# Attention steps over two heads of each of two key groups, with one output bank for two steps

### Which function is being tuned?

```python
xn = _layernorm(x)                              # x: (16, 512, 128)
q = (xn @ w_q).reshape(B, S, 16, 8)
k = (xn @ w_k).reshape(B, S, 4, 8)
v = (xn @ w_v).reshape(B, S, 4, 8)
q, k = rope(rms_norm(q)), rope(rms_norm(k))
k, v = repeat(k, 4, axis=2), repeat(v, 4, axis=2)
scores = tanh(einsum('bqhd,bkhd->bhqk', q, k) / sqrt(8) / 50) * 50
probs = softmax(where(causal, scores, -inf))
y = einsum('bhqk,bkhd->bqhd', probs, v).reshape(B, S, 128) @ w_o
# experts: h = relu(xn @ W1[e] + b1[e]); o = h @ W2[e] + b2[e], weighted over the top 2
return x + y + layer_norm(xn + experts, gamma, beta)
```

### What does the change do?

A step `g = 2s + p` takes heads of two neighbouring key groups, two of each. The columns of `w_q` are reordered on GpSimd after their load, and the rows of `w_o` by eight loads instead of one. The parity of a head then stands for its key group, and the second pairing of keys falls away. The values of the first step of a pair lie in the lower 16 of each head's 32 columns, those of the second in the upper 16, and both steps add into one output bank, which is copied, transposed and normalised once for two steps.

```diff
-W_LOADS = 10
+W_LOADS = 17
+V_AT = 16
...
-        k_rows = sb("k_rows", [P, T, KV + 1, TERMS, HD], bf16)
+        k_rows = sb("k_rows", [P, T, KV, TERMS, HD], bf16)
...
-        kT = [sb(f"kT{i}", [P, KV, SEQ], bf16) for i in range(2)]
-        v_aug = [sb(f"v_aug{i}", [P, T, KV, 32]) for i in range(2)]
+        kT = [sb(f"kT{i}", [P, KV // 2, SEQ], bf16) for i in range(2)]
+        v_aug = [sb(f"v_aug{i}", [P, T, 2, 2, 32]) for i in range(2)]
...
-                    weights(((w_qkv[:, 0:HEADS * HD], w_q), (w_qkv[:, HEADS * HD:QK], w_k), (w_qkv[:, QK:QKV], w_v)))
+                    weights(((w_q_rows, w_q), (w_qkv[:, HEADS * HD:QK], w_k), (w_qkv[:, QK:QKV], w_v)))
...
+                    heads = w_o.rearrange("(p a s v d) c -> s v a p d c", p=2, a=2, s=2, v=2)
+                    weights([(w_out[2 * HD * n:2 * HD * (n + 1), :], heads[n // 4, n // 2 % 2, n % 2]) for n in range(HEADS // 2)])
...
+            pool.wait_ge(w_loaded, 16 * W_LOADS)
+            for s in range(2):
+                for p in range(2):
+                    at = (2 * s + p) * REP * HD
+                    nc.gpsimd.tensor_copy(w_qkv[:, at:at + REP * HD].rearrange("k (v a d) -> k v a d", v=2, a=2),
+                                          w_q_rows.rearrange("k (p a s v d) -> k p s v a d", p=2, a=2, s=2, v=2)[:, p, s])\
+                        .then_inc(w_ordered, 1)
...
-                    last = nc.tensor.matmul(dst[:, at:at + cols], kT[par][rows, (g - head % 2) % KV, i * P:(i + 1) * P],
+                    last = nc.tensor.matmul(dst[:, at:at + cols], kT[par][rows, g % 2, i * P:(i + 1) * P],
...
-                    if n >= 1:
-                        pe.wait_ge(y_free, n)
+                    if g % 2 == 0 and n >= 2:
+                        pe.wait_ge(y_free, n // 2)
...
-                        last = nc.tensor.matmul(ps_y[32 * h:32 * h + 32, i * P:SEQ], v_aug[b % 2][:, i, g, :],
-                                                probs[g % 2][:, at:at + SEQ - P * i], start=(i == 0), stop=(i == T - 1),
+                        last = nc.tensor.matmul(ps_y[32 * h:32 * h + 32, i * P:SEQ], v_aug[b % 2][:, i, g % 2, h % 2, :],
+                                                probs[g % 2][:, at:at + SEQ - P * i], start=(i == 0 and g % 2 == 0), stop=(i == T - 1 and g % 2 == 1),
...
-                    pe.wait_ge(w_loaded, 16 * W_LOADS)
+                    pe.wait_ge(w_ordered, KV)
...
-                V.tensor_copy(v_aug[b % 2][:, 2 * half:2 * half + 2, :, 0:HD],
-                              bank[:, :, QK:QKV].rearrange("p u (g d) -> p u g d", g=KV)).then_inc(free, 1)
+                for p in range(2):
+                    at, own = QK + 2 * HD * p, V_AT * p
+                    last = V.tensor_copy(v_aug[b % 2][:, 2 * half:2 * half + 2, p, :, own:own + HD],
+                                         bank[:, :, at:at + 2 * HD].rearrange("p u (a d) -> p u a d", a=2))
+                last.then_inc(free, 1)
...
-                    for g0, g1 in ((0, KV), (KV, KV + 1)):
-                        V.tensor_copy(k_rows[:, :, g0:g1, n:TERMS:3, :],
-                                      part[:, :, HEADS + g0 % KV:HEADS + g0 % KV + g1 - g0, :].unsqueeze(3)
-                                      .broadcast_to([P, T, g1 - g0, c, HD])).then_inc(rows_ready, 1)
+                    V.tensor_copy(k_rows[:, :, :, n:TERMS:3, :],
+                                  part[:, :, HEADS:HEADS + KV, :].unsqueeze(3).broadcast_to([P, T, KV, c, HD])).then_inc(rows_ready, 1)
...
-                V.tensor_copy(y_raw[g % 2][:, :], ps_y[:, :]).then_inc(y_free, 1)
+                V.tensor_copy(y_raw[g // 2][:, :], ps_y[:, :]).then_inc(y_free, 1)
...
-                    if a[2] == 1:
+                    if a[2] == 1 and a[1] % 2 == 1:
                         take_y(a[0], a[1])
```

More of the change, by code:

```diff
@@ L71, in opening @@
             out += [("x_norm", k + 2)]
-    return out + [("k_transpose", 0, 0), ("k_transpose", 0, 1)] + [("q_transpose", 0, t) for t in range(T)]
+    return out + [("k_transpose", 0)] + [("q_transpose", 0, t) for t in range(T)]
 def router_extras():
@@ L101, in s @@
         return ("scores", b, g, k)
-    return ((("normalise_x", b + 1), s(0), s(1), "slot", ("y_transpose", b - 1, 2), s(2), "slot", ("exp", b, 0, 0),
+    return ((("normalise_x", b + 1), s(0), s(1), "slot", s(2), "slot", ("exp", b, 0, 0),
              ("x_transpose", b + 1), s(3), ("pv", b - 1, 3, 0), "slot", s(4), ("pv", b - 1, 3, 1), "slot", ("exp", b, 0, 1),
              ("qkv", b + 1, 0), ("qkv", b + 1, 1), "slot"),
-            (("qk_rms", b + 1, 0), s(0), s(1), "slot", ("y_transpose", b - 1, 3), ("qk_rms", b + 1, 1), s(2), "slot",
+            (("qk_rms", b + 1, 0), s(0), s(1), "slot", ("y_transpose", b - 1, 1), ("qk_rms", b + 1, 1), s(2), "slot",
              ("qk_rms", b + 1, 2), ("exp", b, 1, 0), s(3), ("qk_rms", b + 1, 3), "slot", ("pv", b, 0, 0), s(4), "slot",
@@ L109, in attention_step @@
             (("split", b + 1, 0), s(0), s(1), "slot", ("y_tok", b - 1), s(2), ("split", b + 1, 1), "slot", ("exp", b, 2, 0),
-             s(3), ("split", b + 1, 2), "slot", ("y_transpose", b, 0), ("pv", b, 1, 0), s(4), "slot", ("split", b + 1, 3),
+             s(3), ("split", b + 1, 2), "slot", ("pv", b, 1, 0), s(4), "slot", ("split", b + 1, 3),
              ("exp", b, 2, 1), ("out_proj", b - 1), ("pv", b, 1, 1), "slot"),
-            (s(0), s(1), "slot", ("k_transpose", b + 1, 0), s(2), ("k_transpose", b + 1, 1), "slot", ("exp", b, 3, 0),
-             ("q_transpose", b + 1, 0), s(3), ("y_transpose", b, 1), ("q_transpose", b + 1, 1), "slot", ("pv", b, 2, 0),
+            (s(0), s(1), "slot", ("k_transpose", b + 1), s(2), "slot", ("exp", b, 3, 0),
+             ("q_transpose", b + 1, 0), s(3), ("y_transpose", b, 0), ("q_transpose", b + 1, 1), "slot", ("pv", b, 2, 0),
              ("q_transpose", b + 1, 2), s(4), "slot", ("q_transpose", b + 1, 3), ("exp", b, 3, 1), ("pv", b, 2, 1)))[g]
@@ L251, in build_program @@
         q_rows = sb("q_rows", [P, T, HEADS, TERMS, HD], bf16)
-        k_rows = sb("k_rows", [P, T, KV + 1, TERMS, HD], bf16)
+        k_rows = sb("k_rows", [P, T, KV, TERMS, HD], bf16)
         qT = [sb(f"qT{i}", [P, HEADS // 2, SEQ], bf16) for i in range(2)]
-        kT = [sb(f"kT{i}", [P, KV, SEQ], bf16) for i in range(2)]
-        v_aug = [sb(f"v_aug{i}", [P, T, KV, 32]) for i in range(2)]
+        kT = [sb(f"kT{i}", [P, KV // 2, SEQ], bf16) for i in range(2)]
+        v_aug = [sb(f"v_aug{i}", [P, T, 2, 2, 32]) for i in range(2)]
         probs = [sb(f"probs{i}", [P, SLOTS * SLOT]) for i in range(2)]
         y_raw = [sb(f"y_raw{i}", [P, SEQ]) for i in range(2)]
-        den = [sb(f"den{i}", [P, T * REP]) for i in range(2)]
+        den = [sb(f"den{i}", [P, T * REP * 2]) for i in range(2)]
         y_tok = sb("y_tok", [P, T, HEADS * HD])
@@ L317, in build_program @@
         c_ve, c_rstd, c_tmp = (cut(TILES) for _ in range(3))
+        w_q_rows = probs[0][:, 0:HEADS * HD]
         zero_rows = probs[1][:, 0:ZERO_ROWS * DW]
@@ L328, in build_program @@
         x_loaded = [sem(f"x_loaded{i}") for i in range(X_LOADS)]
-        w_loaded, consts_made = sem("w_loaded"), sem("consts_made")
+        w_loaded, w_ordered, consts_made = sem("w_loaded"), sem("w_ordered"), sem("consts_made")
         zeroed, zero_made = [sem(f"zeroed{i}") for i in range(len(PARTS))], sem("zero_made")
@@ L417, in _ @@
                              (cos2[:, :, :], rope[0].rearrange("(t p) d -> p t d", p=P)),
-                             (sin2[:, :, :], rope[1].rearrange("(t p) d -> p t d", p=P)), (w_out[:, :], w_o),
-                             (gb[:, 0, :], gamma.rearrange("(o e) -> o e", o=1).broadcast_to([P, D])),
+                             (sin2[:, :, :], rope[1].rearrange("(t p) d -> p t d", p=P)), (gb[:, 0, :], gamma.rearrange("(o e) -> o e", o=1).broadcast_to([P, D])),
                              (gb[:, 1, :], beta.rearrange("(o e) -> o e", o=1).broadcast_to([P, D]))))
+                    heads = w_o.rearrange("(p a s v d) c -> s v a p d c", p=2, a=2, s=2, v=2)
+                    weights([(w_out[2 * HD * n:2 * HD * (n + 1), :], heads[n // 4, n // 2 % 2, n % 2]) for n in range(HEADS // 2)])
             sp.wait_ge(zero_made, 2)
@@ L508, in _ @@
             for i in range(2):
-                nc.gpsimd.memset(v_aug[i][:, :, :, :], 0.0).then_inc(consts_made, 1)
+                nc.gpsimd.memset(v_aug[i][:, :, :, :, :], 0.0).then_inc(consts_made, 1)
             nc.gpsimd.iota(rev_e[:, :], pattern=[[-1, E]], base=E, channel_multiplier=0,
@@ L519, in _ @@
             for i in range(2):
-                nc.gpsimd.memset(v_aug[i][:, :, :, HD:HD + 1], 1.0).then_inc(consts_made, 1)
+                for p in range(2):
+                    at = V_AT * p + HD
+                    nc.gpsimd.memset(v_aug[i][:, :, p, :, at:at + 1], 1.0).then_inc(consts_made, 1)
             nc.gpsimd.affine_select(out=ident[:, :], in_=ident[:, :], compare_op=ALU.not_equal, fill=1.0, base=0,
@@ L524, in _ @@
```

(38 more changed lines are left out.)

### What did one profiled run look like?

One profiled execution on the slowest core, in us unless ns is written; L12 is line 12 of the kernel. 1 busy time (PEld: TensorE's weight loads), 2 busy tenths in 40 slices (PEclk: granted clock), 3 DMA queues, 4 the chain that ended last, 5 costly groups with the idle time before them and its releaser, 6 DMA issues.

```text
span 965.0 us, 22282 instructions
## 1 busy us (share of the span) xinstructions
PE 789.5 (82%) x7280; PEld 548.7 (57%) x7280; DVE 741.5 (77%) x2195; ACT 759.0 (79%) x1068; POOL 474.8 (49%) x623
## 2 busy tenths in 40 slices
PE   3557599888889689988899899989999898885773
PEld 3414266665666566756576666667676675663221
DVE  6798878878487586866968688695858779779686
ACT  3279678779788598767989898799988888687890
POOL 1047834368888853433656576464543444334230
PEclk9668799999999799989999999999999999998875
DMA  7901144345666665444666757766566677660221
GB/s 208 406 28 37 35 126 115 108 129 140 172 159 157 152 177 159 137 137 118 168 194 193 199 146 196 184 169 181 164 177 202 192 208 216 184 176 9 66 66 44
DMA packets 146402, 145.55 MB, mean 151 GB/s; under 512 B 38176, under 2 KB 101408, under 8 KB 146288
## 3 DMA queue, kind: packets, MB, share of 16 engines
q1 hardware_dynamic: 137424, 125.90, 47.3%
q0 software_dynamic: 8864, 18.24, 5.3%
HBM read 110.95 MB, written 33.11 MB: 149 GB/s over the span
## 4 chain that ended last, share of the span: by engine, by line
PE 30%; DVE 29%; POOL 15%; ACT 10%; issue 8%; SPq 4%; DMA 3%; DVEq 0%
POOL rows_in L564 9%; PE ps_y L683 6%; PE ps_hid L816 6%; PE ps_misc L804 5%; ACT probs L594 4%; POOL probs L541 4%; ACT probs L602 3%; PE ps_score L668 3%; PE ps_misc L691 2%; POOL rows_out L572 2%; ACT hT L628 2%; PE ps_misc L743 2%; DVE xn_half L1191 2%; DVE xn_half L1186 2%; PE ps_misc L798 2%
## 5 line engine op out<-in xcount | busy, mean ns | idle before, releaser
L594 ACT ACTIVATE probs<-ps_score 128x1024 f32<-128x1024 f32 x320 | 325.4, 1055 | 61.9 <-PE ps_score L668 60.6
L541 POOL TENSOR_SCALAR_AFFINE_SELECT probs<-probs 128x512 f32<-128x512 f32 (+1 forms) x320 | 184.9, 602 | 274.6 <-ACT probs L602 274.2
L602 ACT ACTIVATE probs<-probs 128x2048 f32<-128x2048 f32 (+1 forms) x128 | 302.6, 2364 | 1.5
L628 ACT ACTIVATE hT<-ps_hid,b_t 128x128 f32<-128x128 f32 x596 | 173.3, 396 | 100.9 <-PE ps_hid L816 100.7
L572 POOL DMA_INDIRECT rows_out<-o_row,xs x149 | 151.9, 1020 | 146.9 <-DVE o_row L1142 118.1
L683 PE MATMUL ps_y<-probs,v_aug 128*32 128x512 f32 (+3 forms) x2048 | 181.1, 475 | 23.0 <-POOL probs L541 23.0
L816 PE MATMUL ps_hid<-xsT,w_t 128*128 128x128 f32 x1192 | 166.5, 285 | 9.9 <-DMA b_t<-in_b1t 4.6
L804 PE MATMUL ps_misc<-w_t,hT 128*128 128x128 f32 x1192 | 164.8, 284 | 2.2 <-DVE o_row L1138 2.2
L816 PEld LDWEIGHTS ps_hid<-xsT,w_t 128*128 128x128 f32 x1192 | 152.2, 200 | 13.6 <-DMA b_t<-in_b1t 7.7
L804 PEld LDWEIGHTS ps_misc<-w_t,hT 128*128 128x128 f32 x1192 | 157.2, 204 | 3.2 <-DVE o_row L1138 2.8
L668 PE MATMUL ps_score<-qT,kT 64*128 64x512 bf16 (+3 forms) x1024 | 118.0, 312 | 37.8 <-ACT probs L594 33.7
(11 more groups left out here) (124 smaller groups left out, 932.3 us busy)
## 6 DMA issues: line engine op xcount, KB each, us to landing
w_t<-in_w1t SPq DMA_DIRECT2D x149, 256.0 KB
w_t<-in_w2t SPq DMA_DIRECT2D x149, 256.0 KB
rows_in<-probs SPq DMA_DIRECT2D x18, 580.5 KB, 8.4
xs<-rows_in SPq DMA_DIRECT2D x149, 64.5 KB, 3.0
b_t<-in_b SPq DMA_DIRECT2D x149, 64.0 KB
space<-rows_out SPq DMA_DIRECT2D x16, 512.0 KB, 5.1
x_res<-in_x SPq DMA_DIRECT2D x16, 256.0 KB, 3.7
out<-xn_half SPq DMA_DIRECT2D x16, 256.0 KB, 3.2
```

The source lines that it names most:

```text
L541: nc.gpsimd.affine_select(out=part, in_=part, compare_op=ALU.is_ge, fill=0.0, base=0, pattern=[[0, n] for n in part.shape[1:-1]] + [[1, P] ...
L594: nc.scalar.activation(probs[g % 2][:, k * SLOT:(k + 1) * SLOT], ps_score[(SLOTS * g + k) % 2][:, :], ACT.Tanh, scale=1.0 / (CAP * HD ** 0 ...
L602: nc.scalar.activation(v, v, ACT.Exp, scale=CAP).then_inc(exp_done, 1)
L628: last = nc.scalar.activation(hT[m % T_RING][:, c * P:(c + 1) * P], ps_hid[:, c * P:(c + 1) * P], ACT.Relu, bias=b1_t[m % B_RING][:, c:c + 1])
```

### How long did it take before?

| what | us |
|---|---|
| median of three runs | 970.51 |
| the profiled execution | 966.75 |
| its span | 965.0 |
| TensorE busy (matmuls) | 789.5 (82%) |
| ScalarE busy | 759.0 (79%) |
| VectorE busy | 741.5 (77%) |
| GpSimd busy | 474.8 (49%) |

### What was expected?

The prediction took TensorE and ScalarE to hold the long middle's steps in turn. Gains of 19 us (TensorE) and 9 us (VectorE) make 28 us; less the longer opening, net 24 us: 946 us, range 928 to 964 us.

### Faster or slower?

Run time went down by 2.4%.

The changed kernel takes 945.79 us (median of 4 runs, 940.21 to 949.52); the kernel before, on the same chip, 970.34 us. The ratio is 0.9756, with a 95% interval of 0.9718 to 0.9793: 24.6 us faster.

A forecast was written before the change was run, and what follows sets the result against it.

The forecast's parts named there:

- What is removed: Whole run: half the transposes and copies of attention output and keys go, 32 us of TensorE and 33 us of VectorE.
- The room is ScalarE's idle time: Long middle, 340 to 680 us: ScalarE's work is untouched; over the run it waits 100.7 us for TensorE before hidden activations.
- TensorE's share: Attention steps: about 60% of the 32 us of transposes removed from TensorE's nearly full queue counts, 19 us gained.
- VectorE's share: Attention steps: a fifth of the 43 us of copies and other work removed from VectorE counts, 9 us gained.
- The short copies: VectorE: fewer key-row copies and fewer, wider normalising instructions, less a returning second short copy of v, some 10 us less.
- The opening: Before the first projection: seven more transfers and four GpSimd reordering copies, about 5 us later, less 1 us for key preparation.
- Where the gain would lie: ScalarE's continuous stretches hide part; scatter and final combining stages do not depend on it; about 60% of TensorE's 32 us counts.
- The rival: Nearly everywhere ScalarE and the scatter set the pace, leaving only the longer opening: 975 us; chance 0.08 of slower by over 0.3%.

### Why the total was right, and which of its terms were not

**The cause.** The time was forecast at 946 us and measured at 945.79 us. The gain is mainly work taken off TensorE and VectorE in steps 26 to 57 of the 64 attention steps, where TensorE, in its fixed order, feeds ScalarE: the stretch fell from 467.57 to 446.49 us with ScalarE's work unchanged (400.62 and 400.64 us), and ScalarE's wait for TensorE's hidden activations from 58.5 to 36.5 us. With the removed transposes issued again, the whole took 958.36 us, 0.9865 of the kernel before beside it; with the removed copies made again, 962.58 us (0.9917); with both, 970.92 us (1.004), against 0.9756 for the change itself. With separate outputs for each step and keys still transposed once, it took 960.45 us (0.992): the shared output bank brings about two thirds of the gain, the single set of keys one third.

**What is removed.** Half of the output copies, key copies and their transposes were to go: measured so, 44.1 to 22.0, 21.8 to 11.0, 43.1 to 21.0 and 21.0 to 11.0 us. The Trainium skill's page "TensorE: Matmul & The Clock Gate" (Part 4: PE-mode transpose) says that a transpose's result lands in PSUM and needs a VectorE copy after it; the trace agrees, with a copy of 0.688 us for every output or key set. So a set of transposes taken away is work taken from two engines.

**The room is ScalarE's idle time.** Right from step 26 on. The forecast read it from 340 to 680 us, a stretch that mixes steps without any gain with those that carry it.

**TensorE's share, 60% of 32 us removed, 19 us.** Too large: issued again, the transposes took back 1.1% of the time before, 10.6 us, give or take some 7 us by the intervals of the two ratios. The 32 us were too large already, as durations in the rows overlap: TensorE's busy time fell by 17.4 us (789.5 to 772.1). In the run with the transposes issued again, the second four of an output set start 0.43 to 0.50 us after the first four in 30 of the 32 sets, where four durations of 0.29 us would be 1.2 us.

**VectorE's share, a fifth of 43 us, 9 us.** Too small: made again, the copies took back 1.6%, 15.6 us, give or take some 5 us. Part of it may be the duplicates' own, since the trace of that run loses only 6.1 us in steps 26 to 57, and 5.3 us by step 25, which the kernel before reaches no later than the changed one (403.07 and 404.76 us). VectorE has idle time, but TensorE waits at the places where VectorE is late, and counting VectorE by how full it is misses such waits.

**Waits that neither share had.** Some waits of TensorE belong to the output sets and their places in the order, and not to how much VectorE does. In steps 26 to 57 the output projection waited 6.3 us in three places behind a slot's output on VectorE. The wait was gone after the change and stayed gone (0.2 us or less) with the copies made again, with the transposes issued again and with both, but with separate outputs it was 6.4 us; the rows of the kernel before and of the run with separate outputs:

```profile
PE ps_misc L707 <- DVE o_row L1138: 6.3, 3, 3.0
```

```profile
PE ps_misc L721 <- DVE o_row L1155: 6.4, 4, 2.8
```

Over the whole run TensorE's wait for a copied output before its transposes goes the same way: 14.6 us before, 3.2 after, 4.5 with the copies made again, 13.0 with separate outputs.

**The short copies, "some 10 us less".** Mis-sized. Key-row copies (26.1 to 16.6 us) and normalising (34.9 to 24.9 us), less 2.0 us for the second copy of v, give 17.5 us; with the 32.9 us of large copies the rows fall by 50.4 us. Yet VectorE's busy time fell by only 28.4 us (741.5 to 713.1). Rows overlap in time (all rows of before add up to 801.4 us), and instructions that stayed became longer: all rows together fell by 38.1 us, some 12 us less than those that went.

**The opening, 5 us later and 4 us net.** Too large. The first projection moved from 12.85 to 14.94 us (2.1 us), the first scores from 41.20 to 42.25 us (1.05 us). The eight transfers took 5.45 us to issue, more than forecast, but their data were there 1.3 us after the last issue, where the last transfer of before had taken about 5 us.

**Where the gain would lie.** That scatter stages do not depend on the change was said, but only as a general 60%. In fact steps 0 to 25 gain nothing (403.07 and 404.76 us) and steps 26 to 57 gain 4.5%. That the total came out within 1 us is luck: 19 and 9 us less 4 were forecast, some 10.6 and 15.6 less 1 to 2 were measured, and these misses offset each other. The rival, that ScalarE and the scatters set the pace and only the longer opening remains, fits the first 40% of the run, of which GpSimd's part is shown: with part of the masking of steps 11 to 20 left out, steps 10 to 21 took 10.0 us less in the kernel before and 11.0 us less in the changed one. But the change gained nothing there with the shorter masks either (159.46 and 159.29 us), so what hides it there is not shown.

**Left open.** Of the 21.1 us of steps 26 to 57, 7.7 us did not return when both engines' work did (459.90 us, where the kernel before took 467.57). Fewer hand-overs between the two engines, the moved places of the output transposes (the 6.3 us wait of the output projection goes with the output sets) and the normalising in fewer instructions are candidates; none was tried by itself. Noise is a less likely one: in the second pair of traces, of the two kernels with part of the early masking left out, these steps took 469.52 and 446.22 us, within 2 us of the first pair.

### What carries over to other kernels?

Follow one event that occurs in every step through both traces before explaining a total: it shows in which stage a gain is made and in which there is none. A transpose and its copy load two engines and a hand-over; merging two half-filled sets into one can save on all three, and what that is worth is read from the wait of the engine that they feed, not from busy shares. When work is put back as a test, look whether the cost and the waits return in the same steps: here duplicates cost 11.0 us in steps where the original work had cost nothing, and did not bring back waits that belonged to the order.

### What did the runs show of the hardware?

**One stretch goes with the granted clock.** In steps 22 to 25 TensorE is busy for 92% of the time. The change issues 17 matmuls fewer there (489 against 506), but took 59.55 us instead of 58.08, at a granted clock of 0.91 instead of 0.97. Two of the runs above that do more work than the changed kernel were granted 1.00 there and took 55.5 us (copies made again) and 55.2 us (separate outputs); the other traces, at 0.94 to 0.97, took 56.7 to 59.8 us. In the changed kernel the clock fell to 0.50, that is 1.2 GHz, in this slice, right behind one in which TensorE had been busy for only 3.29 of 5 us:

```profile
390.00:395.00 5.00, 3.29 (x29) 2.73 (x28) 4.05 (x15) 4.24 (x8) 0.97 (x1) 0.94 0.48 138
395.00:400.00 5.00, 5.00 (x25) 4.40 (x29) 4.26 (x13) 1.43 (x4) 2.02 (x3) 0.50 0.48 134
400.00:405.00 5.00, 5.00 (x49) 2.88 (x45) 1.59 (x5) 2.95 (x9) 0.97 (x1) 0.88 0.35 101
```

25 matmuls fill the 5 us at the lower clock, 49 the next 5 us at 0.88. The eight matmuls of an expert's second product took 1.91 us at 395.88 us and 1.06 us at 401.76 us. So a few microseconds between these traces go with the clock rather than with the work that was changed.

**VectorE copies became longer beside GpSimd's masks.** The query-row copy of 0.55 us took up to 1.35 us after the change (before never over 0.57). In the changed kernel's timeline:

```profile
629.26 1.35 DVE L1011 COPY q_rows<-part 128x1536 bf16<-128x1536 bf16 x1
...
737.74 0.99 DVE L1011 COPY q_rows<-part 128x1536 bf16<-128x1536 bf16 x1
...
738.82 0.55 DVE L1011 COPY q_rows<-part 128x1536 bf16<-128x1536 bf16 x1
```

```profile
629.18 1.01 POOL L555 TENSOR_SCALAR_AFFINE_SELECT probs<-probs 128x256 f32<-128x256 f32 x2
...
737.10 1.22 POOL L555 TENSOR_SCALAR_AFFINE_SELECT probs<-probs 128x256 f32<-128x256 f32 x2 [0.26 <-ACT probs L616]
```

The masks end at 630.19 and 738.32 us, the long copies at 630.61 and 738.73, 0.42 and 0.41 us later, whenever they had started: they look as if they began only behind the masks. The Trainium skill's page "SBUF — State Buffer" (SBUF: two separate sides) says that VectorE and GpSimd share a pair of ports as an exclusive lock: of a GpSimd instruction and a VectorE instruction in a two-port performance mode, the one that starts first holds the pair for the whole instruction and the other is blocked. The two cases fit that, though no row shows in which mode a copy runs. It may be part of why VectorE instructions that stayed became longer, but two cases are not a count of it.
